# One graph layer on one core: fewer input transfers, a count matrix that begins elsewhere, three banks for the turned tiles, and new orders of work

## Chip, core and metric

The kernel runs on one core of a Trainium2 chip. Its time is in device microseconds (us), the median of several executions; less is better. The core's engines run side by side and wait for each other through semaphores: TensorE (PE in the rows; its weight loads are PEld), VectorE (DVE), ScalarE (ACT), GpSimd (POOL) and SyncE (SP), which here only issues transfers. ACT issues some transfers too. SP and ACT have a DMA queue each, and both queues are served by the same 16 DMA engines.

## What is computed

A graph of 1024 nodes with 512 features each, and 33792 edges given as `src` and `dst`, sorted by `dst`. Two layers with a residual:

```python
h = relu(layernorm(x))
q, k, v = h @ Wq + bq, h @ Wk + bk, h @ Wv + bv
a = q @ k.T / sqrt(512)
a = a * adj + (1 - adj) * -1e6              # adj[src, dst] = 1
x = x + softmax(a) @ v
h = relu(layernorm(x))
agg = segment_sum(h[src], dst) / max(degree(dst), 1)
return x + alpha * (agg @ W.T + b)
```

## The kernel before

**Products.** Everything in float32 is split in a high and a low part in the matmul's own 32-bit format, and a product is three passes: high by high, high by low, low by high. One matmul has 128 rows and 512 columns. ACT copies a PSUM bank out as the high part and DVE subtracts it from the bank, which gives the low part.

**The stages.** (1) `Mk` and `M`: M = Wq Wk^T, from the raw weights, since q k^T = h M h^T and some vectors. (2) `T`: the rows of h are turned (transposed), tiles 0 to 3 by PE through a PSUM bank, tiles 4 to 7 by DVE (`turn`) and two trips through DRAM. (3) `G`: M times turned h, eight products of 12 matmuls in four groups of 512 nodes (G0 to G3 for the first half of the nodes, G4 to G7 for the second), and `V`: h Wv, eight products. (4) `scores`, softmax and attention for eight row tiles. (5) `aggregate`: the normed rows times the count matrix A. (6) the last product with W (`wt`).

**The count matrix.** A[src, dst] holds how often each edge occurs. It is made by "counts": 33 batches of 8 groups of 128 edges. DVE makes two one-hot tiles for a batch (`ohL`, `ohW`: step `o` of its order), PE multiplies them in 8 small matmuls (step `c`), ACT copies the sum out of the bank as `stage` (step `k`), POOL adds it to A at a column read from `col_i` (step `add`). Before them the edge lists are loaded (`src_i`, `dst_i`, and `mid_i`, the middle `dst` of each batch, sent to all partitions) and turned into keys by DVE and ACT. A lies in SBUF as eight rows per partition, each `PITCH` = 20 + 1024 + 20 words long, so that a row of counts begins 80 bytes into its pitch of 4256 bytes.

**What sets the order.** The first 82 us are written out by hand in four strings, one per engine (`PE_ORDER`, `ACT_ORDER`, `DVE_ORDER`, `POOL_ORDER`). An engine does its steps strictly in that order; what it waits for is in the code of each step. Names in the strings: `sum`, `sq`, `rows` are the sum, the square sum and the norm with relu of a row tile on ACT; `mean`, `norm` are the small steps of POOL between them; `M`, `T`, `G`, `V` are the product on PE, its high part on ACT and its low part on DVE; `gsum`, `usum`, `dot` are vector products with the biases on DVE; `bb` is a product of biases; `wv` splits Wv. The number behind a name is the tile; behind `c` and `o` it is how many batches.

**Waits that matter here.** A count of batch q waits on PE for its one-hot tiles and for the stage copy k of batch q-2. DVE's one-hot tiles of batch q wait until PE has used those of batch q-3. Product number i (M0 to M3, G0 to G3, V0 to V3, then V4 V5 V6 G4 G5 G6 V7 G7) goes to bank 2 + i % 4 and waits for the low part of product i-4. T0 to T3 all go to bank 6, so that each waits for the low part of the one before it. G0 waits for the high parts of T0 to T3 and M0 to M3, and in the middle of its 12 matmuls for their low parts. ACT's copy of V(n) waits for DVE's `dot`(n).

**The lines.** In the rows L912 is a G or V product on PE, L979 is M, L972 is Mk, L956 is T, L923 is a count; L515 is `sum`, L518 `sq`, L497 `rows`, L539 `k`, L546 the high part of M, L532 of T on ACT; L629 and L633 are the one-hot tiles, L698 the low part of T, L724 of G on DVE; L901 to L903 are the three passes of scores, attention and the last product; L1063 is `aggregate`. L440 is `add` on POOL. After the product G7 PE goes on with the scores, and its order is the same from there on.

**Transfers at the start.** SP issues, in this order: the first and second part of Wq's first slice, `mid_i`, `src_i`, the second slices of Wq and Wk, x tiles 0 and 1, x tiles 2 and 3, the rest. ACT issues the two parts of Wk's first slice, `dst_i`, the two biases, alpha.

Of the kernel before, what the change touches and what calls it, by code (L numbers as in the profile page):

```python
# [36 lines left out]
P = 128  # L37
# [25 lines left out]
PAD = 20  # L63
# [4 lines left out]
def window(u):  # L68
# [4 lines left out]
assert LEFT <= PAD and SPAN - LEFT <= PAD and NT * SPAN <= 512  # L73
# [18 lines left out]
DVE_ORDER = ("o3 bb o4 M0 o2 T0 o1 M1 T1 o2 T2 M2 M3 o1 T3 gsum o1 usum wv0 turn4 wv1 G0 o1 G1 dot0 o2 turn5 G2 o1 dot1 o1 "
             "turn6 G3 T4 V0 dot2 o1 V1 turn7 dot3 V2 T5 o1 dot4 o1 T6 V3 o2 T7 dot5 V4 o3 dot6 V5 o2 V6 o3 dot7 G4 o1 G5 G6 "
             "V7 G7")
POOL_ORDER = ("mean0 add0 norm0 add1 mean1 add2 norm1 add3 add4 add5 add6 add7 mean2 add8 add9 norm2 mean3 norm3 add10 add11 "
              "add12 add13 add14 add15 add16 add17 add18 add19 add20 add21 add22 add23 add24 add25 add26 add27 add28 add29 "
              "add30 add31 add32")
TURNED = 4
WARM = 6
# [22 lines left out]
def gnn_kernel(nc, x_d, src_d, dst_d, mid_d, wqT_d, wkT_d, wk_d, wq_d, bqrow_d, bkrow_d, u_d, turned_d, rows_d, wv_d, wT_d, bq_d, bk_d, bv_d, b_d, alpha_d, out_d):  # L122
    with ExitStack() as ctx:
# [23 lines left out]
        r_hT, r_G, r_V = (region(32 * KB) for _ in range(3))  # L147
        r_A = region(NT * PITCH * 4)
# [60 lines left out]
        mid_i, col_i = (place(n, [P, NB], I32, r_W1 + 15 * KB + 512 + 256 * i) for i, n in enumerate(("mid_i", "col_i")))  # L209
# [33 lines left out]
        alpha = small("alpha", [P, 1], F32)  # L243
# [11 lines left out]
        ld_edges, ld_mid, ld_wv, ld_wt = (sem(n) for n in ("ld_edges", "ld_mid", "ld_wv", "ld_wt"))  # L255
# [125 lines left out]
        def _(pool):  # L381
# [103 lines left out]
        def _(act):  # L485
            act.dma_start(wk_raw[:, 0, 0:2 * P], wkT_d[0:P, 0:2 * P]).then_inc(ld_wk_first, 16)
            act.dma_start(wk_raw[:, 0, 2 * P:D], wkT_d[0:P, 2 * P:D]).then_inc(ld_wk[0], 16)
            act.dma_start(dst_i[:, :], dst_d).then_inc(ld_edges, 16)
            act.dma_start(bqk[:, 0, :], bq_d).then_inc(ld_bqk, 16)
            act.dma_start(bqk[:, 1, :], bk_d).then_inc(ld_bqk, 16)  # L490
            act.dma_start(alpha[:, :], alpha_d.partition_broadcast(P)).then_inc(ld_b, 16)
# [19 lines left out]
            for step, n in ACT_STEPS:  # L511
# [82 lines left out]
        def _(dve):  # L594
# [8 lines left out]
            def edge_keys():  # L603
# [3 lines left out]
                dve.wait_ge(ld_mid, 16)  # L607
                link(nc.vector.tensor_tensor(win0[:, :, :], rel_i[:, :, :], bcast(mid_i[:, :], 2, BATCH), ALU.add))
# [549 lines left out]
```

## Time and profile before

| | us |
|---|---|
| median of 3 runs | 225.2 (224.81 to 226.13) |
| the profiled execution, its own time | 225.79 |
| its span in the trace | 224.0 |
| PE busy | 216.5 (97% of the span) |
| DVE busy | 167.0 |
| POOL busy | 97.9 |
| ACT busy | 84.5 |
| first score matmul starts at | 81.58 |

The profile page gives an engine's busy time, the granted TensorE clock, and the chain of work that ended last, followed back from the end. The timeline gives the instructions of an engine in order of time, merged where they repeat, with the idle time ahead of one and what ended it. Idle time of an engine that is not the bottleneck costs nothing by itself.

### The profile page before, as it was taken

How to read it: one execution, taken by the hardware profiler on the slowest of the kernel's cores; microseconds unless marked ns; L12 is line 12 of the kernel's file. 1: busy time of each engine (PE TensorE's matmuls, PEld its weight loads, DVE VectorE, ACT ScalarE, POOL GpSimd, SP SyncE). 2: the span in 40 equal slices, each digit the busy share in tenths (PEclk: the TensorE clock that was granted, in tenths of full speed). 3: DMA queues.
4: the chain of work that ended last, by engine and by line, in shares of the span. 5: the costliest groups of instructions: out<-in, count | busy, mean ns of one | idle time of the engine just before them, and what ended most of it. 6: DMA issues, size and time to landing. Idle time of an engine off the chain costs nothing.

```text
span 224.0 us, 3321 instructions
## 1 busy us (share of the span) xinstructions
PE 216.5 (97%) x1140; PEld 172.0 (77%) x1140; DVE 167.0 (75%) x273; ACT 84.5 (38%) x160; POOL 97.9 (44%) x126
## 2 busy tenths in 40 slices
PE   8899799999999999999999999999999999999995
PEld 6456578677877788887888888888888888888884
DVE  6788999699999934877999999997764852262223
ACT  3289998554436230143136232341243211340000
POOL 8533665605344539991218366553654215000000
PEclk9999999999999999999999999999999999999999
DMA  5899500534300011344453525323206000002222
GB/s 147 303 394 396 223 1 0 97 94 136 70 31 1 3 44 51 97 133 148 106 178 94 148 65 166 92 96 100 89 3 187 0 0 0 3 3 93 94 94 94
DMA packets 15938, 22.81 MB, mean 102 GB/s; under 512 B 2224, under 2 KB 9392, under 8 KB 15792
## 3 DMA queue, kind: packets, MB, share of 16 engines
q1 hardware_dynamic: 15056, 22.18, 31.3%
q10 hardware_dynamic: 864, 0.40, 0.7%
q8 instruction: 10, 0.16, 0.3%
q14 instruction: 8, 0.07, 0.1%
HBM read 15.23 MB, written 7.34 MB: 101 GB/s over the span
## 4 chain that ended last, share of the span: by engine, by line
PE 79%; DVE 10%; DMA 7%; ACT 1%; issue 1%; SPq 1%; POOLq 0%; DVEq 0%
PE bank L901 16%; PE bank L903 16%; PE bank L902 16%; PE bank L1063 13%; PE bank L912 11%; DMA xs<-in_x 4%; PE bank L923 3%; DVE ohL L629 2%; PE bank L979 2%; DMA u_sb<-u_dram 2%; DVE g_scr L667 2%; DVE ohW L633 1%; DVE uh L676 1%; DMA u_dram<-u_col 1%; DVE hT_lo L698 1%
## 5 line engine op out<-in xcount | busy, mean ns | idle before, releaser
L440 POOL TENSOR_TENSOR A<-A,stage 128x296 f16 x33 | 26.2, 793 | 29.3 <-ACT stage L539 25.7
L1063 PE MATMUL bank<-A,h_lo 128*128 128x512 f32 x64 | 25.3, 396 | 0.0
L1063 PE MATMUL bank<-A,h_hi 128*128 128x512 f32 x64 | 25.2, 394 | 0.0
L901 PE MATMUL bank<-V_hi,pT_hi 128*128 128x512 f32 x64 | 25.0, 391 | 0.0
L902 PE MATMUL bank<-V_lo,pT_hi 128*128 128x512 f32 x64 | 24.9, 390 | 0.0
L903 PE MATMUL bank<-V_hi,pT_lo 128*128 128x512 f32 x64 | 24.9, 389 | 0.0
L901 PE MATMUL bank<-hT_hi,GT_hi 128*128 128x512 f32 x64 | 24.9, 389 | 0.0
L902 PE MATMUL bank<-hT_lo,GT_hi 128*128 128x512 f32 x64 | 24.9, 389 | 0.0
L903 PE MATMUL bank<-hT_hi,GT_lo 128*128 128x512 f32 x64 | 24.9, 389 | 0.0
L629 DVE TENSOR_TENSOR ohL<-bank,lo_b 128x1024 bf16<-128x1024 bf16 x33 | 22.5, 681 | 0.9 <-PE bank L923 0.8
L497 ACT ACTIVATE h2f<-xs,nmr,rstd 128x512 f32<-128x512 f32 x8 | 6.5, 816 | 36.6 <-POOL nmr L419 36.6
L568 ACT ACTIVATE pr<-pr,negmax 128x1024 f32<-128x1024 f32 x8 | 9.2, 1154 | 28.7 <-DVE negmax L831 28.7
L883 DVE SCALAR_TENSOR_TENSOR o_sb<-bank,rdeg,xs 128x512 f32<-128x512 f32 (+1 forms) x9 | 6.2, 692 | 14.6 <-PE bank L903 14.6
L809 DVE TENSOR_REDUCE dsum<-A 128x128 fp32r<-128x1024 f32 x8 | 17.0, 2126 | 0.0
L417 POOL TENSOR_SCALAR var_e<-mv 128x1 f32<-128x1 f32 x8 | 2.7, 335 | 32.3 <-DVE mv L640 32.3
L923 PEld LDWEIGHTS bank<-ohW,ohL 128*128 128x128 bf16 x264 | 11.3, 105 | 5.7 <-issue 3.5
L539 ACT ACTIVATE stage<-bank 128x296 f16<-128x296 f32 x33 | 12.6, 412 | 7.3 <-PE bank L923 7.3
L633 DVE TENSOR_TENSOR ohW<-bank,key_b 128x576 bf16<-128x576 bf16 x33 | 14.7, 446 | 0.0
L460 POOL TENSOR_SCALAR pr<-pr,negc 128x1024 f32<-128x1024 f32 x8 | 11.9, 1492 | 5.6 <-DVE turned L838 5.3
L1063 PEld LDWEIGHTS bank<-A,h_lo 128*128 128x128 f32 x64 | 12.0, 188 | 2.9
L1063 PEld LDWEIGHTS bank<-A,h_hi 128*128 128x128 f32 x64 | 12.0, 188 | 2.8
L901 PEld LDWEIGHTS bank<-V_hi,pT_hi 128*128 128x128 f32 x64 | 12.0, 188 | 2.8 <-DVE pT_lo L816 0.3
(138 smaller groups left out, 499.8 us busy)
## 6 DMA issues: line engine op xcount, KB each, us to landing
turned_dram<-turned SPq DMA_DIRECT2D x32, 128.0 KB, 2.3
pT_f<-turned_dram SPq DMA_DIRECT2D x8, 512.0 KB, 3.3
xs<-in_x SPq DMA_DIRECT2D x4, 512.0 KB, 9.1
out_dram<-o_sb SPq DMA_DIRECT2D x7, 256.0 KB, 2.0
wv_raw<-in_wv SPq DMA_DIRECT2D x1, 1024.0 KB, 12.3
wk_rows<-in_wk SPq DMA_DIRECT2D x1, 1024.0 KB, 13.2
wq_rows<-in_wq SPq DMA_DIRECT2D x1, 1024.0 KB, 12.3
rows_dram<-rows_tn SPq DMA_DIRECT2D x16, 64.0 KB, 1.9
```

The source lines that it names most:

```text
L440: nc.gpsimd.tensor_tensor(part, f(part), stage[q % STAGES][:, :, :], ALU.add).then_inc(added, 1)
L460: nc.gpsimd.tensor_scalar(pr[i % 2][:, :], pr[i % 2][:, :], 0.0, negc[:, i:i + 1], ALU.mult, ALU.add).then_inc(filled, 1)
L539: nc.scalar.activation(stage[n % STAGES][:, :, :].rearrange("p h d -> p (h d)"), bank[n % 2][:, 0:NT * SPAN], ACT.Copy).then_inc(count_kep ...
L629: nc.vector.tensor_tensor(ohL[:, q % RING, :, :].rearrange("p b (m two) -> p b m two", two=2), bcast(ps_iotaL.rearrange("p (m two) -> p m ...
L633: nc.vector.tensor_tensor(ohW[:, q % RING, :, 0:row].rearrange("p b (m two) -> p b m two", two=2), bcast(ps_iotaW.rearrange("p (m two) -> ...
L809: nc.vector.tensor_reduce(dsum[:, i * P:(i + 1) * P], A_f[:, :, i * P:(i + 1) * P].rearrange("p h d -> p d h"), AX.X, ALU.add).then_inc(de ...
L901: mm(out, lhs[0][a], rhs[0][b], start=(first and k == 0), stop=False)
L902: mm(out, lhs[0][a], rhs[1][b], start=False, stop=False)
L903: last = mm(out, lhs[1][a], rhs[0][b], start=False, stop=(final and k == len(pairs) - 1))
L912: last = mm(out, lhs[a], rhs[b], start=(first and k == 0), stop=(final and k == len(pairs) - 1))
L923: last = mm(out, ohL[:, q % RING, u, :], ohW[:, q % RING, u, :].rearrange("p (h d) -> p h d", h=NT), start=(u == 0), stop=(u == BATCH - 1) ...
L1063: last = mm(bank[AGG_BANK[n]][:, :], h2[hl][:, h, m * P:(m + 1) * P], A[:, h, half * HALF:(half + 1) * HALF], start=(h == 0 and hl == 0), ...
```

## The change

Four things are changed, and no arithmetic:

1. **Transfers.** `src_i`, `dst_i` and `mid_i` become one tile `edges_i` of 561 words per partition, loaded by one transfer, third in ACT's queue. The biases and alpha become one tile `vecs` of 9 words per partition, loaded by one transfer, fourth in ACT's queue. SP issues two transfers less ahead of the second slices of the weights and of x; ACT issues two less. All steps that waited for the middle targets alone now wait for the whole edge tile.
2. **Where A begins.** `PAD` is 24 in place of 20, `PITCH` is 4288 bytes in place of 4256, and A is pushed forward so that each row of counts begins at a multiple of 64 bytes. SBUF before A stays where it was. The allocation's addresses show that before the change A began at a multiple of 64 and its rows of counts at 16 or 48 bytes past one; all the tiles behind A (`xs`, `wv`, `M`, `pT`, `pr`, `wt`) began at a multiple of 64. After the change the rows of counts begin at a multiple of 64 and all the tiles behind A 32 bytes past one. Several small tiles move into free room behind the one-hot tiles.
3. **Turned tiles.** T0 and T2 go to bank 6, T1 to bank 2, T3 to bank 3. T1 waits for the low part of M0, T3 for that of M1, T2 for the low part of T0. The products 4 and 5 (G0, G1), which use banks 2 and 3 next, wait for the low parts of T1 and T3.
4. **Orders.** All four strings are new.

```diff
-PAD = 20
+PAD = 24
...
-PE_ORDER = ("Mk0 Mk1 bb c3 M0 c2 M1 T0 c1 M2 c1 T1 c1 M3 c1 T2 c1 T3 c2 G0 G1 c1 G2 G3 c1 V0 c1 V1 c2 V2 c2 V3 c1 V4 V5 c2 "
-            "V6 c2 G4 c3 G5 c2 G6 c2 V7 c2 G7")
+PE_ORDER = ("Mk0 Mk1 c3 M0 c1 bb M1 c1 T0 c1 M2 c2 M3 c1 T1 T2 c1 T3 G0 c2 G1 c1 G2 G3 c2 V0 c1 V1 V2 c2 V3 c2 V4 c2 V5 c1 "
+            "V6 c2 G4 c1 G5 c2 G6 c2 V7 c1 G7 c2")
...
+T_BANK = (6, 2, 6, 3)
...
+        at[0] += (-(at[0] + PAD * 4)) % 64
         r_A = region(NT * PITCH * 4)
...
-                    sp.dma_start(mid_i[:, :], mid_d.partition_broadcast(P)).then_inc(ld_mid, 16)
-                    sp.dma_start(src_i[:, :], src_d).then_inc(ld_edges, 16)
...
-            act.dma_start(dst_i[:, :], dst_d).then_inc(ld_edges, 16)
-            act.dma_start(bqk[:, 0, :], bq_d).then_inc(ld_bqk, 16)
-            act.dma_start(bqk[:, 1, :], bk_d).then_inc(ld_bqk, 16)
-            act.dma_start(alpha[:, :], alpha_d.partition_broadcast(P)).then_inc(ld_b, 16)
+            act.dma_start(edges_i[:, :], edges_d).then_inc(ld_edges, 16)
+            act.dma_start(vecs[:, :], vecs_d).then_inc(ld_bqk, 16)
...
-                dve.wait_ge(ld_mid, 16)
-                link(nc.vector.tensor_tensor(win0[:, :, :], rel_i[:, :, :], bcast(mid_i[:, :], 2, BATCH), ALU.add))
+                dve.wait_ge(ld_edges, 16)
+                link(nc.vector.tensor_tensor(win0[:, :, :], rel_i[:, :, :], bcast(mid_i, 2, BATCH), ALU.add))
...
-                    if n >= 1:
-                        pe.wait_ge(hT_lo, n)
+                    if n == 2:
+                        pe.wait_ge(hT_lo, 1)
+                    if n % 2:
+                        pe.wait_ge(proj_lo, n // 2 + 1)
...
+                    if i in (4, 5):
+                        pe.wait_ge(hT_lo, 2 * (i - 3))
```

PE, from the second count group to G0. The names: `ident,h` is a turned tile, `wk_raw,wq_raw` is M, `ohW,ohL` a count (x8 is one batch), `hT_hi,M_hi` is G0. Before:

```order
L923 MATMUL bank<-ohW,ohL 128x8x9 x8
L956 MATMUL bank<-ident,h_71 128x128 x4
L923 MATMUL bank<-ohW,ohL 128x8x9 x8
L979 MATMUL bank<-wk_raw,wq_raw 128x512 x2
L923 MATMUL bank<-ohW,ohL 128x8x9 x8
L956 MATMUL bank<-ident,h_71 128x128 x4
L923 MATMUL bank<-ohW,ohL 128x8x9 x8
L956 MATMUL bank<-ident,h_71 128x128 x4
L923 MATMUL bank<-ohW,ohL 128x8x9 x16
L912 MATMUL bank<-hT_hi,M_hi 128x512 x4
```

After:

```order
L982 MATMUL bank<-wk_raw,wq_raw 128x512 x2
L924 MATMUL bank<-ohW,ohL 128x8x9 x16
L982 MATMUL bank<-wk_raw,wq_raw 128x512 x2
L924 MATMUL bank<-ohW,ohL 128x8x9 x8
L959 MATMUL bank<-ident,h_71 128x128 x8
L924 MATMUL bank<-ohW,ohL 128x8x9 x8
L959 MATMUL bank<-ident,h_71 128x128 x4
L913 MATMUL bank<-hT_hi,M_hi 128x512 x4
```

T1 stands behind M3 now and right before T2, and the two batches that stood between T3 and G0 stand behind G0.

ACT, from its first sums of x to the second copy out of a count bank (`xsum` is `sum`, `xsq` is `sq`, `stage` is `k`, M_hi the high part of M0). Before:

```order
L515 ACTIVATE h_71,xsum<-xs 128x512 x2
L518 ACTIVATE h_71,xsq<-xs,nmean 128x512
L539 ACTIVATE stage_110<-bank 128x296
L539 ACTIVATE stage_111<-bank 128x296
L518 ACTIVATE h_71,xsq<-xs,nmean 128x512
L539 ACTIVATE stage_112<-bank 128x296
L515 ACTIVATE h_71,xsum<-xs 128x512 x2
L539 ACTIVATE stage_113<-bank 128x296
L546 ACTIVATE M_hi<-bank 128x512
```

After:

```order
L517 ACTIVATE h_71,xsum<-xs 128x512 x3
L541 ACTIVATE stage_110<-bank 128x296
L520 ACTIVATE h_71,xsq<-xs,nmean 128x512 x2
L541 ACTIVATE stage_111<-bank 128x296
L517 ACTIVATE h_71,xsum<-xs 128x512
L548 ACTIVATE M_hi<-bank 128x512
```

The first stage copy stands behind three sums, the third of which needs the second transfer of x; both squares stand behind it.

DVE, from the sums over the weights' rows to its first `dot` (`u_col` is `usum`, `rows_tn` is `turn4`, `wv_lo` the low part of Wv, `c_f` is `dot0`, GT_lo the low part of G0 and so on). Before:

```order
L682 TENSOR_TENSOR wv_lo<-wv_raw,wv_hi 128x1024
L689 STREAM_TRANSPOSE rows_tn_63<-h_71 128x4x4x32
L682 TENSOR_TENSOR wv_lo<-wv_raw,wv_hi 128x1024
L724 SCALAR_TENSOR_TENSOR GT_lo<-bank,g_142,GT_hi 128x4x128
L629 TENSOR_TENSOR ohL<-bank,lo_b 128x1024
L633 TENSOR_TENSOR ohW<-bank,key_b 128x576
L724 SCALAR_TENSOR_TENSOR GT_lo<-bank,g_142,GT_hi 128x4x128
L707 ISA uh_76,c_f<-h_71,u_sb 128x512
```

After:

```order
L725 SCALAR_TENSOR_TENSOR GT_lo<-bank,g_140,GT_hi 128x4x128
L690 STREAM_TRANSPOSE rows_tn_63<-h_71 128x4x4x32
L630 TENSOR_TENSOR ohL<-bank,lo_b 128x1024
L634 TENSOR_TENSOR ohW<-bank,key_b 128x576
L683 TENSOR_TENSOR wv_lo<-wv_raw,wv_hi 128x1024
L630 TENSOR_TENSOR ohL<-bank,lo_b 128x1024
L634 TENSOR_TENSOR ohW<-bank,key_b 128x576
L683 TENSOR_TENSOR wv_lo<-wv_raw,wv_hi 128x1024
L690 STREAM_TRANSPOSE rows_tn_64<-h_71 128x4x4x32
L630 TENSOR_TENSOR ohL<-bank,lo_b 128x1024
L634 TENSOR_TENSOR ohW<-bank,key_b 128x576
L725 SCALAR_TENSOR_TENSOR GT_lo<-bank,g_140,GT_hi 128x4x128 x2
```

The low part of G0 and `turn4` stand ahead of the low parts of Wv, and three batches of one-hot tiles and `turn5` stand ahead of `dot0`.

## Rows read from the trace of the kernel before

**Rows 1.** The page: busy us of each engine, share of the span, instructions.

```profile
PE 216.5 (97%) x1140; PEld 172.0 (77%) x1140; DVE 167.0 (75%) x273; ACT 84.5 (38%) x160; POOL 97.9 (44%) x126
```

**Rows 2.** Waits of PE: who released it; us in total, times, longest.

```profile
PE bank L956 <- DVE hT_lo L698: 1.4, 1, 1.4
PE bank L912 <- DVE GT_lo L724: 1.0, 3, 0.4
...
PE bank L923 <- ACT stage L539: 0.6, 2, 0.3
```

**Rows 3.** The chain that ended last, in order of time: start, us, what.

```profile
11.57 1.34 ACT h L515 x4
...
13.32 0.81 ACT h L518 x2
```

**Rows 4.** By stretch: us; busy PE, PEld, DVE, ACT, POOL; clock, DMA share, GB/s.

```profile
3.90:8.10 4.20, 4.20 (x12) 3.03 (x11) 2.35 (x5) 1.42 (x3) 3.84 (x2) 1.00 0.65 186
8.10:11.50 3.40, 2.74 (x8) 0.98 (x7) 3.30 (x9) 1.59 (x5) 0.85 (x2) 1.00 1.00 384
...
20.00:28.40 8.40, 6.89 (x69) 4.55 (x68) 7.97 (x15) 8.11 (x19) 4.73 (x8) 1.00 0.69 265
```

**Rows 5.** Transfers: KB and us to landing; SP's issues of x, and their landing.

```profile
src_i<-in_src SPq DMA_DIRECT2D x1, 132.0 KB, 6.0
...
3.52 1.43 SPq L324 DMA_DIRECT2D xs<-in_x  x2
...
DMA to landing us min/median/max: 8.0/8.5/8.9
```

**Rows 6.** Timeline of PE: start, us, instructions, idle before them and its releaser.

```profile
9.66 3.67 PE L972 MATMUL bank<-wk_raw,wq_raw 128*128 128x512 f32 x8 [0.66 <-DMA wk_raw<-in_wkT]
...
13.53 0.75 PE L923 MATMUL bank<-ohW,ohL 128*128 128x72 bf16 x16
...
27.47 0.75 PE L923 MATMUL bank<-ohW,ohL 128*128 128x72 bf16 x16
28.36 1.17 PE L912 MATMUL bank<-hT_hi,M_hi 128*128 128x512 f32 x4
...
81.58 0.39 PE L901 MATMUL bank<-hT_hi,GT_hi 128*128 128x512 f32 x1
```

**Rows 7.** Timeline of ACT, same columns.

```profile
14.04 0.70 ACT L539 ACTIVATE stage<-bank 128x296 f16<-128x296 f32 x2
...
17.49 0.59 ACT L546 ACTIVATE M_hi<-bank 128x512 fp32r<-128x512 f32 x1
17.97 0.81 ACT L497 ACTIVATE h<-xs,nmr,rstd 128x512 f32<-128x512 f32 x1
```

**Rows 8.** Timeline of DVE, same columns.

```profile
7.08 0.43 DVE L608 TENSOR_TENSOR win<-rel_i,mid_i 128x264 f32<-128x264 int32 x1 [1.79 <-DMA mid_i<-in_mid]
...
10.38 0.45 DVE L633 TENSOR_TENSOR ohW<-bank,key_b 128x576 bf16<-128x576 bf16 x1
...
29.53 0.68 DVE L667 CUSTOM_DVE_ANT_0 g_scr<-wk_rows,bq_row 128x512 f32<-128x512 f32 x1
...
33.15 0.68 DVE L629 TENSOR_TENSOR ohL<-bank,lo_b 128x1024 bf16<-128x1024 bf16 x1
...
36.94 1.22 DVE L682 TENSOR_TENSOR wv_lo<-wv_raw,wv_hi 128x1024 fp32r<-128x1024 f32 x1
...
43.86 0.69 DVE L707 CUSTOM_DVE_ANT_0 uh<-h,u_sb 128x512 f32<-128x512 f32 x1 [1.69 <-DMA u_sb<-u_dram]
```

**Rows 9.** The chain again: a V product after a count, attention, aggregate.

```profile
61.07 2.82 PE bank L912 x12
...
163.57 11.18 PE bank L1063 x48
...
175.21 0.23 PE bank L901
...
180.65 18.62 PE bank L1063 x80
```

More of the change, by code:

```diff
@@ L70, in window @@
     return STEP * u
-assert LEFT <= PAD and SPAN - LEFT <= PAD and NT * SPAN <= 512
+assert PITCH % 16 == 0 and LEFT <= PAD and SPAN - LEFT <= PAD and NT * SPAN <= 512
 assert P * (SPAN // APART + 1) * (WIN // STEP + 1) < EXACT
-PE_ORDER = ("Mk0 Mk1 bb c3 M0 c2 M1 T0 c1 M2 c1 T1 c1 M3 c1 T2 c1 T3 c2 G0 G1 c1 G2 G3 c1 V0 c1 V1 c2 V2 c2 V3 c1 V4 V5 c2 "
-            "V6 c2 G4 c3 G5 c2 G6 c2 V7 c2 G7")
-ACT_ORDER = ("sum0 sum1 sq0 k0 k1 sq1 k2 sum2 sum3 k3 M0 rows0 k4 rows1 T0 sq2 sq3 k5 M1 T1 k6 rows2 k7 M2 k8 T2 rows3 M3 k9 "
-             "T3 sum4 sum5 wv0 sq4 k10 sq5 wv1 sum6 sum7 sq6 rows4 sq7 rows5 G0 k11 k12 G1 rows6 G2 k13 k14 rows7 T4 G3 V0 "
-             "V1 k15 k16 V2 k17 k18 k19 T5 V3 T6 V4 k20 k21 T7 k22 k23 V5 k24 V6 G4 k25 k26 G5 k27 k28 G6 k29 k30 V7 k31 G7 "
+PE_ORDER = ("Mk0 Mk1 c3 M0 c1 bb M1 c1 T0 c1 M2 c2 M3 c1 T1 T2 c1 T3 G0 c2 G1 c1 G2 G3 c2 V0 c1 V1 V2 c2 V3 c2 V4 c2 V5 c1 "
+            "V6 c2 G4 c1 G5 c2 G6 c2 V7 c1 G7 c2")
+ACT_ORDER = ("sum0 sum1 sum2 k0 sq0 sq1 k1 sum3 M0 k2 k3 rows0 rows1 M1 T0 k4 sq2 k5 sq3 k6 M2 sum4 k7 M3 rows2 rows3 T1 T2 "
+             "T3 sum5 sq4 k8 k9 sq5 k10 wv0 k11 G0 sum6 sum7 rows4 k12 rows5 wv1 G1 k13 k14 G2 sq6 sq7 T4 rows6 G3 k15 T5 V0 "
+             "rows7 V1 k16 k17 k18 k19 V2 T6 k20 k21 V3 k22 T7 k23 k24 V4 V5 k25 k26 V6 k27 k28 G4 k29 G5 G6 k30 V7 k31 G7 "
              "k32")
[L92 to L95, printed above, removed]
+DVE_ORDER = ("o6 M0 bb o2 T0 o1 M1 o3 M2 M3 T1 T2 T3 o1 gsum usum G0 turn4 o1 wv0 o1 wv1 turn5 o1 G1 G2 dot0 o2 T4 turn6 o1 "
+             "G3 dot1 dot2 V0 o1 V1 turn7 o3 T5 dot3 V2 V3 T6 o3 T7 dot4 dot5 V4 o1 V5 o3 dot6 V6 o1 G4 G5 o1 dot7 o1 G6 V7 "
+             "G7")
+POOL_ORDER = ("mean0 norm0 mean1 add0 add1 add2 norm1 add3 add4 mean2 add5 add6 add7 norm2 add8 add9 mean3 add10 add11 norm3 "
               "add12 add13 add14 add15 add16 add17 add18 add19 add20 add21 add22 add23 add24 add25 add26 add27 add28 add29 "
@@ L208, in gnn_kernel @@
                  for i in range(STAGES)]
-        mid_i, col_i = (place(n, [P, NB], I32, r_W1 + 15 * KB + 512 + 256 * i) for i, n in enumerate(("mid_i", "col_i")))
+        col_i = place("col_i", [P, NB], I32, r_W1 + 15 * KB + 512)
         past_w = place("past_w", [P, 1], F32, r_W1 + 15 * KB + 992)
@@ L242, in gnn_kernel @@
         deg, deg_g, rdeg = (small(n, [P, NT], F32) for n in ("deg", "deg_g", "rdeg"))
-        alpha = small("alpha", [P, 1], F32)
         dbad = small("dbad", [P, 2], F32)
@@ L427, in _ @@
             nc.gpsimd.memset(f(A_wide[:, NT // 2:NT, :]), 0.0).then_inc(cleared, 1)
-            pool.wait_ge(ld_mid, 16)
-            link(nc.gpsimd.tensor_scalar(col_i[:, :], mid_i[:, :], N - 1, PAD - LEFT, ALU.min, ALU.add))
+            pool.wait_ge(ld_edges, 16)
+            link(nc.gpsimd.tensor_scalar(col_i[:, :], mid_i, N - 1, PAD - LEFT, ALU.min, ALU.add))
             def add_batch(q):
@@ L1134 @@
         "x": _np.asarray(inputs["x"]),
-        "src": columns(inputs["src"]), "dst": columns(inputs["dst"]), "mid": _np.asarray(inputs["dst"])[P * MID::P * BATCH],
+        "edges": _np.concatenate([columns(inputs["src"]), columns(inputs["dst"]),
+                                  _np.tile(_np.asarray(inputs["dst"])[P * MID::P * BATCH], (P, 1))], axis=1),
         "wqT": _np.asarray(inputs["L0_gnn_Wq"]).T, "wkT": _np.asarray(inputs["L0_gnn_Wk"]).T,
@@ L1139 @@
         "wv": _np.asarray(inputs["L0_gnn_Wv"]), "wT": _np.asarray(inputs["L1_gnn_W"]).T,
-        "bq": columns(inputs["L0_gnn_bq"]), "bk": columns(inputs["L0_gnn_bk"]),
+        "vecs": _np.concatenate([columns(inputs["L0_gnn_bq"]), columns(inputs["L0_gnn_bk"]),
+                                 _np.tile(_np.asarray(inputs["L1_gnn_alpha"]).reshape(1), (P, 1))], axis=1),
         "bv": _np.asarray(inputs["L0_gnn_bv"]), "b": _np.asarray(inputs["L1_gnn_b"]),
-        "alpha": _np.asarray(inputs["L1_gnn_alpha"]).reshape(1),
     }
```

60 lines of the change are left out of this document (32 added, 28 removed).

## The prediction

> **What bounds the kernel now.** I read the busy times first [rows 1]: PE is busy for 216.5 of 224.0 us, so at a fixed amount of PE work all that can be won is the 7.5 us in which it stands, and whatever makes single matmuls shorter. The waits of PE come next [rows 2, 6]: 1.4 us of T3 for the low part of T2 (they share bank 6), 1.0 us of three V products for low parts of G, 0.6 us of counts for stage copies, 0.7 us of the last Mk for weights. That is 3.7 us, all ahead of the first score matmul at 81.58; most of the rest lies at the very start and in the last stores. Then the chain of work [rows 3]: it goes through ACT's sums of x from 11.57 on, right behind the landing of x (issued at 3.52, landed 8.0 later [rows 5]), so the first stretch is set by data and by ACT, not by PE alone. The stretches agree: from 20.0 to 28.4 ACT is busy for 8.11 of 8.40 us, PE for 6.89 [rows 4]. Last the rows of the aggregate [rows 9], for the second item of the change.
>
> **Part 1, the transfers.** From 3.9 to 8.1 the DMA engines move 186 GB/s, and from 8.1 on 384 [rows 4]. In the slow stretch they work on the edge lists, the middle targets, the biases and alpha, in rows of 1056, 132, 16 and 4 bytes, next to the second slices of the weights. Its 4.2 us moved 0.78 MB, which take 2.0 us at 384 GB/s. The change keeps the bytes, puts two transfers (256 rows of 2244 and 36 bytes) in the place of six (768 rows), and issues x 0.95 us sooner, as SP has two issues less ahead of it. The gain in the landing of everything behind lies between 0 (the stretch is slow for another reason) and 2.2 us; I take 1.2. What that is worth: (a) The last Mk loses its wait. PE is gapless from 3.9 to 8.1 [rows 4], so the most that can come is the 0.66 us and a refill, 0.8; `bb` moves behind M0 too, 0.4 us, so the first count starts at 12.35 in place of 13.53 [rows 6]. (b) The keys. DVE began them with `mid_i` at 7.08 and had the first one-hot pair at 10.83 [rows 8], 3.75 us later. The one tile must land by 8.6 to serve a count at 12.35. The last of the three pieces landed at 2.1 + 6.0 = 8.1 [rows 5], so I take no cost. The bounds are 0 and 2.0 us, if the tile landed at 10.6 for having twice the bytes of a single list.
>
> The Trainium skill, page "DMA: Bandwidth & Descriptors", section on queues, rings and completion order, says that each DMA engine takes turns between the queues that have work for it. By that rule the big edge tile in ACT's queue runs in turns with the weights in SP's and holds them up by its own 0.29 MB, 0.75 us at 384 GB/s, which speaks against my 1.2 us; the weights would still land no later than before, since those bytes lay ahead of them already.
>
> **Part 2, the orders up to G0.** ACT is the bound, so I add up its queue from the first stage copy k0 to the high part of T3 at the spacing of its steps: k 0.30, M or T copy 0.48, `rows` 0.72 [rows 7], square 0.81, sum 0.67 [rows 3]. Before: 10 k, 3 squares, 2 sums, 8 copies, 4 `rows` = 3.0 + 2.4 + 1.3 + 3.8 + 2.9 = 13.4, and it took from 14.04 to just ahead of G0 at 28.36 [rows 6], so 0.8 was gaps. After: 8 k, 4 squares, 2 sums, 8 copies, 4 `rows` = 2.4 + 3.2 + 1.3 + 3.8 + 2.9 = 13.6; with the same gaps 14.4. k0 follows the first count: 12.35 + 0.28 + 0.2 = 12.85, if x tiles 2 and 3, which `sum2` ahead of it needs, have landed by 12.2 (before: issued at 4.0, landed 8.9 later, 12.9 [rows 5]). So T3's high part is done at 27.2 and G0 starts at 27.3, 1.05 sooner. But two batches of counts that ran in the shadow of ACT's T3 (the row at 27.47 [rows 6]) now stand behind G0: 0.65 us. Net 0.4. The bank change by itself would give the 1.4 us of T3's wait; here it doesn't, since T2 now waits some 0.7 us for `rows2` and G0 some 0.9 us for T3's high part. With ACT full, that is the old wait under new names.
>
> **Part 3, the orders from G0 to the scores.** DVE is next: it stands 1.69 us at `dot0` for `u_sb`, and `gsum` takes 3.6 us, a batch 0.97, `usum` 2.85, a half of Wv 1.15 [rows 8]; a pass over 512 columns, a `turn` too, is 0.65. In the new order: T3's low part at 28.0, batch, `gsum`, `usum`, G0 at 36.1; `turn4`, batch, half, batch, half 41.0; `turn5`, batch 42.6; G1 43.3, G2 43.9; `dot0`, two batches, T4, `turn6`, batch, G3 at 49.4. PE with 2.73 us a product, 2.82 behind a count [rows 9] and 0.29 a batch asks for them at V0 40.0, V1 43.1, V2 46.1, V3 49.4. So the waits for G's low parts shrink from 1.0 us to 0.2, two of the four being tight; one of the counts' two waits of 0.3 us goes as well. What waits in the new order later (V4's copy on ACT behind two stage copies, G4's behind k28) comes a good 0.5 us ahead of its reader. At the end two batches stand behind G7: the last additions to A, which the masks need, come 0.65 us later after G7, but so do the scores. Gain of the part: 0.8 + 0.3 = 1.1; with another 0.2 from DVE's regained slack, which covers the short waits that the list leaves out, 1.3. Sum of parts 1 to 3: 1.7 us. Its bounds: 0.3 (the loads come no sooner, both tight places are missed) and 2.4 (x lands 2 us sooner, ACT's gaps close).
>
> **Part 4, where A begins.** The 48 first aggregate matmuls take 11.18 us and the 80 others 18.62, 232.8 ns each; the 24 on V between 175.21 and 180.65 take 226.7 [rows 9]. Both read 512 columns. A's rows are the only moving operand that begins off a multiple of 64 bytes, and the difference, 6.1 ns, over 128 matmuls is 0.78 us to be had. But everything behind A is pushed to 32 bytes past such a multiple, and `wv` and `wt` are moving operands: 96 matmuls of V, 96 of the last product. If 32 bytes cost what 16 and 48 cost, this loses 192 x 6.1 = 1.17 us. No row has an operand at 32. The size of the step speaks a little for the loss: at 226.7 / 512 = 0.443 ns a column, 6.1 ns are 14 columns or 55 bytes, nearer to a piece of 64 bytes than of 32. The sum of this part is between -0.8 and +0.4, and I take -0.1, nearer to the loss.
>
> The Trainium skill, page "SBUF — State Buffer", section "Specifications (TRN2)", gives lines of 16 bytes. A's rows began at multiples of 16 already, so by that rule neither gain nor loss would come, and the sum would be that of parts 1 to 3 alone.
>
> **Sum.** 225.79 (the profiled execution: span 224.0 and 1.79 around it) - 1.7 - 0.1 = 224.0. That execution lies 0.6 above the median of its runs, so on the median's scale 225.2 - 1.8 = 223.4.
>
> **The rivals.**
> (A) The loads come no sooner: x tiles 2 and 3 land at 12.9, k0 waits behind `sum2` until 13.5 and Mk keeps its wait. G0 starts at 28.0, part 2 becomes a loss of 0.3: 225.2 - 1.0 - 0.1 = 224.1. For it: the same bytes pass the same engines. Against: rate and row size fall together.
> (B) The tight places are missed, at T2, G0, V1 and V3 by 0.2 to 0.3 us each: 224.3. For it: durations of one execution, added up over 60 steps. Against: ACT and DVE had small gaps before too, which are in the sum.
> (C) The shift costs nothing and A's rows are cured: 225.2 - 1.7 - 0.8 = 222.7, or 222.2 with more of x's landing.
> (D) Where A begins does nothing, neither way; the 6.1 ns belong to the aggregate, whose bank changes after every second matmul: 225.2 - 1.7 = 223.5. Only single rows would show it.
> (E) Slower. k0 stands behind `sum2`, so every us by which x tiles 2 and 3 land after 12.2 moves k0, all of ACT's queue, T3 and G0 by one, and no free bank helps. The gain is gone from a landing at 14.0, and the kernel is slower by over 0.5% from 15.1; a landing at 15.5 gives 226.7. For it: ACT is busy throughout [rows 4]. Against: x would have to land 2.6 us later than it does, behind as many bytes.
>
> **How the numbers follow.** The forecast, with part 4 between -0.3 and +0.4 (D in it), 223.1 to 223.9: 0.50. A or B, 224.0 to 225.0: 0.28. C, 222.0 to 222.8: 0.15. E, above 226.3: 0.07. From 222.2 to 225.0 no more than 0.2 is left out. About 0.5% or 1.1 us is what a measurement of this kernel tells from no change: faster is below 224.1, so C and the forecast, less a bit at its upper edge: 0.63. Within: 0.29. Slower: 0.08.
>
> **What would show it.** Over 250 GB/s from 3.9 to 8.1; no wait in the second Mk; the first count at 12.2 to 12.6; G0 at 27.0 to 27.6 with 0.6 to 1.0 us of idle time ahead of it; no wait of DVE for `u_sb`; the first score matmul at 79.6 to 80.3; 226.7 ns for a matmul on A, and 226.7 or 232.8 for one on `wt`, which decides part 4. The prediction is wrong in its main step if the first score matmul comes after 81.

## The result, and the profile after

The changed kernel takes 226.09 us (median of 14 runs, 225.12 to 226.76) where the kernel before, run beside it, takes 224.81. The ratio on record is 1.0047, 95% interval 1.0026 to 1.0068; this ratio and all ratios below are estimated from the fast runs, to the kernel before on the same chip, and are not the quotients of the medians (here 1.0057). The changed kernel is slower by half a per cent, 2.7 us above the prediction and outside its range.

The page of the kernel after answers to [rows 1]:

```profile
PE 218.1 (97%) x1140; PEld 171.4 (76%) x1140; DVE 168.2 (75%) x273; ACT 84.5 (38%) x160; POOL 96.1 (43%) x126
```

The same 1140 PE instructions are busy for 1.6 us longer, while the early loads moved faster, as was hoped. By stretch, answering to [rows 4] (us; busy PE, PEld, DVE, ACT, POOL; clock, DMA share, GB/s):

```profile
3.90:8.10 4.20, 4.20 (x12) 3.06 (x12) 1.88 (x2) 0.46 (x2) 3.67 (x2) 1.00 0.97 289
```

The slow stretch moves 289 GB/s in place of 186. The waits of PE, answering to [rows 2]:

```profile
PE bank L924 <- DVE ohW L634: 1.0, 2, 0.6
...
PE bank L913 <- ACT hT_hi L534: 0.9, 1, 0.9
```

Its timeline of PE, answering to [rows 6]:

```profile
5.54 6.79 PE L975 MATMUL bank<-wk_raw,wq_raw 128*128 128x256 f32 x16
12.17 0.75 PE L924 MATMUL bank<-ohW,ohL 128*128 128x72 bf16 x16
13.30 0.47 PE L924 MATMUL bank<-ohW,ohL 128*128 128x72 bf16 x8 [0.38 <-DVE ohW L634]
...
24.70 0.66 PE L959 MATMUL bank<-ident,h 128*128 128x128 f32 x4 [0.63 <-ACT h L499]
...
27.06 1.17 PE L913 MATMUL bank<-hT_hi,M_hi 128*128 128x512 f32 x4 [0.94 <-ACT hT_hi L534]
...
40.45 0.47 PE L924 MATMUL bank<-ohW,ohL 128*128 128x72 bf16 x8 [0.61 <-DVE ohW L634]
...
80.47 0.47 PE L902 MATMUL bank<-hT_hi,GT_hi 128*128 128x512 f32 x1
```

Mk has no wait, the first count comes at 12.17, G0 at 27.06 behind 0.94 us of idle time, the first score at 80.47, 1.1 us sooner than in the trace of before. So against that trace the loss lies behind the first score. The chain of work, answering to [rows 3] and [rows 9] (start, us, what):

```profile
1.64 5.91 DMA edges_i<-in_edges
...
7.65 0.49 DVE win L610
...
44.09 5.65 PE bank L913 x24
50.34 2.87 PE bank L913 x12
...
163.55 11.12 PE bank L1068 x48
...
180.72 18.52 PE bank L1068 x80
```

The same stretch of V in the kernel before (a piece of the chain holds the end of its last matmul too, so pieces of the same length are compared):

```profile
54.93 5.54 PE bank L912 x24
```

A product of G or V, which is twelve matmuls, takes 2.87 us where it took 2.82, and the aggregate hardly gained (80 matmuls in 18.52 us for 18.62). The last attention, in the timeline of PE; every third matmul is shown:

```profile
177.76 0.40 PE L902 MATMUL bank<-V_hi,pT_hi 128*128 128x512 f32 x1
...
178.46 0.40 PE L902 MATMUL bank<-V_hi,pT_hi 128*128 128x512 f32 x1
...
179.16 0.40 PE L902 MATMUL bank<-V_hi,pT_hi 128*128 128x512 f32 x1
...
179.86 0.40 PE L902 MATMUL bank<-V_hi,pT_hi 128*128 128x512 f32 x1
```

They are 0.70 us apart, 233 ns a matmul; [rows 9] had 226.7. There the moving operand is V, which the change did not move at all. Only its stationary partner pT went 32 bytes further. From G to the last product every matmul of 512 columns became slower, except those of the scores, and of the aggregate, which was slow already: 96 of G, 96 of V, 192 of the attention, 96 of the last product. At the price of the attention that is 480 x 6.5 ns = 3.1 us. The chain puts G and V nearer to 4.5 ns each (5.65 us for 5.54 over 24), which makes 2.7. My part 4 counted 192 of the 480.

### The profile page after: what moved, and what is told of

It reads as the page before. It is cut to its first block, busy times and chain, and to the rows that moved or that the text cites. A ratio compares the mean times of both kernels' runs of the same rounds, so it can differ in the third digit from the quotient of the medians.

```text
span 224.4 us, 3319 instructions
## 1 busy us (share of the span) xinstructions
PE 218.1 (97%) x1140; PEld 171.4 (76%) x1140; DVE 168.2 (75%) x273; ACT 84.5 (38%) x160; POOL 96.1 (43%) x126
## 4 chain that ended last, share of the span: by engine, by line
PE 83%; DVE 12%; DMA 3%; ACTq 0%; issue 0%; ACT 0%; DVEq 0%
PE bank L902 17%; PE bank L904 16%; PE bank L903 16%; PE bank L913 15%; PE bank L1068 13%; PE bank L924 3%; DVE ohL L630 3%; DMA edges_i<-in_edges 3%; DVE g_scr L668 2%; DVE ohW L634 2%; PE bank L982 2%; DVE uh L677 1%; DVE hT_lo L699 1%; DVE M_lo L721 1%; DVE wv_lo L683 1%; DVE key_b L620 0%
## 5 line engine op out<-in xcount | busy, mean ns | idle before, releaser
L810 DVE TENSOR_REDUCE dsum<-A 128x128 fp32r<-128x1024 f32 x8 | 16.0, 2004 | 0.0
L924 PE MATMUL bank<-ohW,ohL 128*128 128x72 bf16 x264 | 13.6, 208 | 1.0 <-DVE ohW L634 1.0
L903 PEld LDWEIGHTS bank<-V_lo,pT_hi 128*128 128x128 f32 x64 | 12.0, 188 | 2.9
```

The source lines that it names most:

```text
L810: nc.vector.tensor_reduce(dsum[:, i * P:(i + 1) * P], A_f[:, :, i * P:(i + 1) * P].rearrange("p h d -> p d h"), AX.X, ALU.add).then_inc(de ...
L903: mm(out, lhs[0][a], rhs[1][b], start=False, stop=False)
L924: last = mm(out, ohL[:, q % RING, u, :], ohW[:, q % RING, u, :].rearrange("p (h d) -> p h d", h=NT), start=(u == 0), stop=(u == BATCH - 1) ...
```

## The experiments

Addresses follow from the sizes of the regions. hT, G and V are 32 KB each. A was 8 x 1064 x 4 = 34,048 bytes = 133 x 256, so in the kernel before **both operands of every matmul in G, V, scores, attention and last product stood at the same place modulo 256 bytes, and only the rows of A did not**. After, the regions behind A stand 32 bytes off hT, G, V. Besides place, I had three parts to price: transfers, orders with banks, and A.

**Undoing the place in two ways.** e1 moves what is behind A back to multiples of 64; e2 has A as before, and the rest of the change.

```
e1_realigned:  r_A = region(NT * PITCH * 4)
             + at[0] += (-at[0]) % 64
e2_old_a:    - PAD = 24
             + PAD = 20
             - at[0] += (-(at[0] + PAD * 4)) % 64
```

> The changed kernel with the tiles behind the count matrix moved on by 32 more bytes, so that they begin at a multiple of 64 again; nothing else. Theory S (where tiles begin): a matmul one of whose two operands begins 32 bytes past a multiple of 64 takes about 6.6 ns more. In the changed kernel these are the G, V, attention and last products, 96 + 96 + 192 + 96 = 480, 3.2 us. So the time falls by 3.0 to 3.3 us against the changed kernel, to about 0.991 of the kernel before, attention goes back to 226.7 ns a matmul. Rival O (the orders or the transfers cost it): within 0.5 us of the changed kernel, 1.004 of before. Rival C (the matmuls are slower for a reason of the run, such as load on the chip): attention stays at 233.

> As e1_realigned, but the count matrix too lies as before the change (pad of 20 words, rows of counts 16 or 48 bytes past a multiple of 64). So it is the change without its second item. Theory S with the step of my prediction (6.1 ns of A's rows come from where they begin): 0.8 us slower than e1_realigned, aggregate at 232.8 ns against 226.7. What the changed kernel's trace says (231.5 ns with A at 64): 0.15 us slower, 232.8 against 231.5.

e1 took 225.52, ratio 1.0019 (0.9991 to 1.0046): 0.6 us came back where 3.0 to 3.3 were expected. e2 took 224.70, ratio 0.9980 (0.9955 to 1.0004), faster than e1 where I expected it to be slower. In e1's chain:

```profile
43.97 5.59 PE bank L914 x24
...
73.73 2.84 PE bank L914 x12
...
76.88 2.87 PE bank L914 x12
```

and in the last attention in e1's timeline of PE, two matmuls that are twelve apart:

```profile
176.82 0.40 PE L903 MATMUL bank<-V_hi,pT_hi 128*128 128x512 f32 x1
...
179.62 0.40 PE L903 MATMUL bank<-V_hi,pT_hi 128*128 128x512 f32 x1
```

V (43.97) is halfway. The last G at 76.88 is as slow as ever, and so is the attention (2.80 us for twelve, 233 ns each), though every operand of these now begins at a multiple of 64. That refutes the rule by which the prediction and these expectations were reckoned. What e1 did leave is a distance of 64 bytes, modulo 256, between the two operands. This one run also shows the direction to matter at 64: in V the moving operand stands 64 bytes further and the price is half, in G and the attention the stationary one does and the price is full. So a new theory, M in the expectations: **the spacing goes by the distance of the moving from the stationary operand modulo 256 bytes.** It also fits [rows 9]: A's rows, 4256 bytes apart, are never a multiple of 64 from h2 (16 or 48 past one in turn). And it fits that A at its new place gained so little: 4288 bytes put the rows at distances 128, 64, 0 and 192 in turn, and only every fourth is at 0.

**The transfers alone, the orders alone**, both with A as before.

```
e3_transfers: PE_ORDER, ACT_ORDER, DVE_ORDER, POOL_ORDER of before
            - T_BANK = (6, 2, 6, 3)
            + T_BANK = (6, 6, 6, 6)
e4_orders:    orders and banks of after, and the loads of before:
            + act.dma_start(edges_i[:, ET:2 * ET], dst_d)
            + sp.dma_start(edges_i[:, 2 * ET:], mid_d.partition_broadcast(P))
            + sp.dma_start(edges_i[:, 0:ET], src_d)
```

> As e2_old_a, with the four orders and the bank of the turned tiles of the kernel before: the new transfers alone. By my reading the last Mk loses its wait (0.8 us) and x lands 1 us sooner, but T3's wait for the low part of T2 stays: 0.6 to 1.1 us under the kernel before. Rival: it is lost at T3 and at the low parts of G, and the time is that of before within 0.3 us.

> As e2_old_a, with the transfers of the kernel before: the new orders and banks alone. If the orders need the earlier x, as I priced it in rival A (k0 behind sum2), 0.3 to 1.0 us under the kernel before and 0.8 to 1.4 us over e2_old_a. Rival: the orders bring all of it by themselves, and it equals e2_old_a within 0.3 us.

e3: 0.9969 (0.9942 to 0.9996). e4: 1.0037 (1.0011 to 1.0064). The transfers gain about 0.7 us, as expected. The orders, which I had given the larger part of 1.7 us, lose by themselves, where I expected 0.3 to 1.0 us of gain. And e2 against the changed kernel shows where the shift is paid: e2's first score comes at 79.75, 0.7 us sooner than 80.47. G0 accounts for 0.25 of it (26.81 against 27.06). The rest comes in G and V, where PE in both kernels has almost no gap from V0 to the scores. So in the changed kernel part of the loss lies ahead of the first score, where the gain of the loads hides it.

**The shift alone, and a shift by 128.** f1 is the kernel before with one line; h2 is e3 with one line, at a multiple of 64 and of 128.

```
f1_shift32:      r_A = region(NT * PITCH * 4)
               + at[0] += 32
h2_e3_shift128:  r_A = region(NT * PITCH * 4)
               + at[0] += 128
```

> The kernel before with one edit: everything in SBUF behind the count matrix A lies 32 bytes further on (A itself, hT, G and V stay). Nothing else differs, so the front is the front of before. Theory M (the spacing of a pair of products goes by the distance of the moving and the stationary operand modulo 256 bytes): G (stationary M moved), V (moving wv moved), the attention (stationary pT moved) and the last products (moving wt moved) go from 226.7 to about 233 ns each, scores stay at 226.7, the aggregate stays at 232.8. That is some 480 products x 6.5 ns, +3.1 us in the span, and the time about 1.013 of before, less what the attention hides. Rival C (the place costs nothing, the loss of the changed kernel is elsewhere): spacings 226.7 throughout and the time within 0.3% of before. It also gives a second trace of the front of before: the first score at 81.6 again, or sooner if that profiled run (0.6 to 1.0 us above its median) was late in its front.

> The new transfers alone with A in its old place (e3_transfers), and everything behind A 128 bytes further on: a multiple of 64 and of 128, but half of 256. Theory M: G, V, attention and last products near 233 ns, scores 226.7, aggregate 232.8; span about 222.6 + 3.0. Rival (what counts is whether an operand begins on a 64-byte or a 128-byte boundary relative to the others): all at 226.7, span 222.6.

f1 took 227.10, ratio 1.0081 (1.0056 to 1.0106). The chain of f1:

```profile
54.14 5.67 PE bank L913 x24
...
63.87 2.87 PE bank L913 x12
...
164.28 11.16 PE bank L1064 x48
...
181.51 18.59 PE bank L1064 x80
```

h2 ran once (225.64 us), so I use its rows alone. Its chain:

```profile
52.66 5.68 PE bank L913 x24
...
162.82 11.19 PE bank L1064 x48
...
180.05 18.60 PE bank L1064 x80
```

24 matmuls of V take 5.67 and 5.68 us, by 32 bytes and by 128 alike; the aggregate keeps its 232.5. That is what M says of these rows, and a rule by which a multiple of 64 or 128 is enough is excluded. The size came out smaller: 480 slower matmuls are 2.7 to 3.1 us, and f1 lost 1.8; the span of h2 is 223.8, 1.2 over the 222.6 of e3, where I expected 3.0. The waits of PE in f1:

```profile
PE bank L957 <- DVE hT_lo L699: 1.4, 1, 1.4
...
PE bank L924 <- ACT stage L540: 0.6, 2, 0.3
```

No matmul waits for a low part of G any more (1.0 us in [rows 2]), and the first score comes at 81.20. Up to V3 PE waits for the others in the trace of before, and slower matmuls fill those waits. From V3 on it has almost no gap: from its start at 50.79 to the first score f1 takes 30.41 us, and before took 30.00 from 51.58, so here the price is paid, 0.4 us. That f1's first score is sooner all the same comes from its front: the load `u_sb` landed after 3.6 us, and after 4.7 in the trace of before. Behind the first score f1 takes 144.1 us and before 142.4, 1.7 for the 288 matmuls of attention and last product (288 x 6.5 ns = 1.9 us).

**All operands at 32.** e3 with every tile, hT, G, V and A too, 32 bytes further on.

```
j1_all32:  - at = [start + (-start) % 32]
           + at = [start + (-start) % 32 + 32]
```

> The kernel of e3_transfers with every tile in SBUF 32 bytes further on, hT, G and V and A too, so that each operand begins 32 bytes past a multiple of 64 and the distances between them are kept. Theory M (only the distance of the moving from the stationary operand, modulo 256, counts): spacings as in e3_transfers, 226.7 ns everywhere and 232.7 in the aggregate; span 222.6, give or take 0.7 for the landing of the loads. Rival S (an operand that begins at 32 is slow by itself): 233 ns in G, V, scores, attention and last products, span 3 us longer.

j1 ran once too (224.31 us, span 222.5 where 222.6 was expected). Its chain:

```profile
53.51 5.54 PE bank L912 x24
...
162.14 11.17 PE bank L1063 x48
...
179.22 18.62 PE bank L1063 x80
```

These are the numbers of before. An operand at 32 costs nothing as long as its partner is at 32 too.

**A at distance 0.** Rows 4352 = 17 x 256 bytes apart and their counts at the place of h2 modulo 256. This takes 768 bytes more, found by small tiles that move into the gaps between the rows. h4 is e3 with it, h5 is e2 with it, and two more, j3 and j4, have it with the old loads.

```
- PAD = 20
+ PAD = 32
+ USED = 20
+ at[0] += (r_hT - at[0] - PAD * 4) % 256
  r_A = region(NT * PITCH * 4)
+ at[0] += (r_hT - at[0]) % 256
+ holes.extend([r_A + (t * PITCH + PAD + N + 24) * 4, 64] for t in range(NT - 1))
- nc.vector.memset(f(A_wide[:, 0:NT // 2, :]), 0.0)
+ nc.vector.memset(f(A_wide[:, 0:NT // 2, PAD - USED:PAD + N + USED]), 0.0)
```

> The new transfers alone, and the rows of A spaced 4352 bytes with their counts a multiple of 256 bytes from h2, wt, M, wv and pT (small tiles stand in the gaps between the rows; the room behind A moves by 1024 bytes, a multiple of 256; the clearing of A leaves the gaps out). Theory M: all products at 226.7 ns, the aggregate too: 128 x (232.7 - 226.7) = 0.77 us less than e3_transfers: span about 221.8, time about 0.9935 of before. Rival D (the aggregate is slow because it changes banks after each pair): aggregate stays at 232.7 and the time is that of e3_transfers, 0.997. Rival C: nothing changes either.

> The same arrangement of A in the whole changed kernel (new transfers, new orders, three banks). Theory M: 0.77 us less than with the old place of A (e2_old_a, 0.998): time about 0.9945, if the aggregate is what ends last; less if the weights of the last product land late again (in the trace of e2_old_a wt_raw took 6.9 us where it took 5.3 to 5.6 in three others, and PE waited 0.7 for it). If that late landing belongs to the new orders it is seen again and this kernel stays 0.3% behind h4_e3_aligned; if it was chance, this kernel is as fast as h4_e3_aligned or 0.3 to 0.5 us faster, since its first score is sooner.

> The kernel before (old transfers, old orders, one bank) with A's rows at distance 0, the two count tiles packed as in the others: theory M gives 0.77 us less than before, a ratio of 0.9965, and the aggregate at 226.7. With the new transfers on top it was 0.9894; so if the transfers are worth 0.7 us this gives 0.9925 to 0.9965. Rival C: 1.000.

> The new orders and the three banks with old transfers, on the arrangement of j3_before_aligned. With the old place of A the orders alone made 1.0037 of before. Theory W (the orders trade waits and bring nothing by themselves, and the rest of that loss is the late landing of the last weights, 6.7 us where others took 5.3): slower than j3_before_aligned by 0.2 to 0.4%, and wt_raw's landing over 6.5 us in this trace again. Rival (chance): wt_raw lands in 5.3 us, and the ratio is that of j3_before_aligned within 0.2%. If the orders are worth what the prediction gave them (1.1 to 1.7 us), it is 0.5 to 0.8% faster.

The chain of h4:

```profile
53.54 5.54 PE bank L927 x24
...
162.12 10.89 PE bank L1078 x48
...
178.95 18.13 PE bank L1078 x80
```

The aggregate is at 226.7 ns a matmul (18.13 / 80). The bank changes are as before, so they were never the cause. h4 is the best version: 222.97 us, 1.1% under the kernel before and 1.5% under the changed one.

| | A as before | A at distance 0 |
|---|---|---|
| old loads, old orders | 1 | j3: 0.9958 (0.9921 to 0.9996) |
| new loads, old orders | e3: 0.9969 (0.9942 to 0.9996) | h4: 0.9894 (0.9863 to 0.9924) |
| old loads, new orders | e4: 1.0037 (1.0011 to 1.0064) | j4: 0.9979 (0.9937 to 1.0021) |
| new loads, new orders | e2: 0.9980 (0.9955 to 1.0004) | h5: 0.9939 (0.9914 to 0.9964) |

Three chips stand behind this table: e2, e3 and e4 ran on one, h4 and h5 on a second, j3 and j4 on a third, each beside runs of the kernel before. Each part has four pairs here; those of the orders are all within one chip, those of A at distance 0 are across chips but for j3. A single difference hardly exceeds its own error. By my estimate from the widths of the intervals the mean of four is good to about 0.2%: the new loads are worth -0.31, -0.57, -0.64 and -0.40%, mean -0.5% or 1.1 us; A at distance 0 -0.42, -0.75, -0.58, -0.41%, mean -0.5% or 1.2 us, where 128 x 6.1 ns gave 0.8 (the traces have 0.85: from the first score to the end of the span 142.4 us in before and e3, 141.5 in j3 and h4); the new orders with their banks +0.37, +0.11, +0.21, +0.45%, mean +0.3% or 0.6 us, the wrong way each time. With the shift (after against e2, +0.67%) this makes the result: -0.5 + 0.3 + 0.7 = +0.5%.

**The banks alone**, on h4.

```
j2_banks:  - T_BANK = (6, 6, 6, 6)
           + T_BANK = (6, 2, 6, 3)
           - if n >= 1: pe.wait_ge(hT_lo, n)
           + if n == 2: pe.wait_ge(hT_lo, 1)
           + if n % 2: pe.wait_ge(proj_lo, n // 2 + 1)
             (projections)
           + if i in (4, 5): pe.wait_ge(hT_lo, 2 * (i - 3))
```

> h4_e3_aligned (new transfers, old orders, A's rows at distance 0) with the turned tiles on banks 6, 2, 6, 3 and the waits that go with it, nothing else. The wait of T3 for the low part of T2 is 1.36 us there. If nothing is queued behind it that comes late, PE gains up to 1.36 us and G0 starts at about 26.1: time 0.983 to 0.985 of before. Rival: G0 waits for the high part of T3 on ACT, which is busy throughout: PE's wait moves from T3 to G0, the gain is 0 to 0.3 us, time 0.988 to 0.990. Third case: T3's copy on ACT comes sooner in the queue but DVE's low parts, gsum and usum set V's products as before: G0 sooner, first score not.

0.9936 (0.9903 to 0.9968), no faster than h4 (0.9894, on another chip) and above all that I expected (0.983 to 0.990). Its G0 comes at 27.15 and its first score at 80.04, against 27.46 and 80.20 in h4. Its waits of PE:

```profile
PE bank L973 <- ACT h L513: 1.1, 1, 1.1
...
PE bank L1082 <- DVE xs L867: 0.6, 1, 0.6
```

T3's wait of 1.4 us for the low part of T2 became one of 1.1 us for ACT's norm of its own rows. The new orders do the same. PE's waits in j3 (old orders):

```profile
PE bank L976 <- DVE hT_lo L718: 1.4, 1, 1.4
PE bank L992 <- DMA wk_raw<-in_wkT: 1.1, 1, 1.1
...
PE bank L943 <- ACT stage L559: 0.6, 2, 0.3
PE bank L932 <- DVE GT_lo L744: 0.4, 1, 0.4
```

and in j4, which differs by the new orders and banks alone:

```profile
PE bank L932 <- ACT hT_hi L552: 1.0, 1, 1.0
PE bank L943 <- DVE ohW L653: 0.8, 1, 0.8
PE bank L978 <- ACT h L517: 0.6, 1, 0.6
PE bank L994 <- DMA wk_raw<-in_wkT: 0.3, 1, 0.3
PE bank L943 <- ACT stage L559: 0.3, 1, 0.3
```

The timelines of PE put the start of G0 at 27.84 and of the first score at 80.06 in j3, and here at 27.42 and 80.26 in j4:

```profile
27.42 1.17 PE L932 MATMUL bank<-hT_hi,M_hi 128*128 128x512 f32 x4 [0.95 <-ACT hT_hi L552]
...
80.26 0.48 PE L921 MATMUL bank<-hT_hi,GT_hi 128*128 128x512 f32 x1
```

G0 comes 0.4 us sooner and the first score 0.2 later: from G0 on, the new orders do two more batches of counts (0.65) and have the wait of 0.8 for a one-hot pair, at the count ahead of V0 (40.80), against 0.3 and 0.4 us of waits gone. That adds up to 0.3 later, near the 0.2 seen.

h5 against h4 is the same pair with the new loads. Its first score comes at 80.69 against 80.20, and its counts wait:

```profile
PE bank L938 <- DVE ohW L648: 1.3, 2, 0.8
```

The other row of j2, for `xs` in the aggregate, is seen in e2 too (0.7) and smaller in e4 (0.4). In these three the load of the last weights, issued when the last attention weights are done, landed after 6.6, 6.9 and 6.7 us; in the nine other runs and in the two kernels of the study after 5.1 to 5.6. All three have the new banks, but so have e1, h5, j4 and the changed kernel, in which the load landed in time. ACT in e2:

```profile
172.75 1.92 ACT L575 ACTIVATE wt_hi<-wt_raw 128x2048 fp32r<-128x2048 f32 x1 [1.61 <-DMA wt_raw<-in_wT]
```

The expectations of h5 and j4 set this apart from the orders. With the new orders their loads landed after 5.1 and 5.3 us, and both kernels are still slower than h4 and j3, by 0.45 and 0.21%. So the late landing is not what makes the orders lose. As single traces show it, it may be chance; what causes it stays open.

## Why the prediction was wrong, step by step

**The step that failed is part 4.** It took -0.1 us with an outer bound of +0.4; the place of A and of what is behind it cost 1.5 us (after 1.0047, e2 0.9980). Two things in it were wrong. It took the price for a property of the moving operand's own address, so it counted only `wv` and `wt` as movers. G, where the stationary M moved, and the attention, where the stationary pT did, were left out, and the attention has the most matmuls and no slack. And it read [rows 9] as "A is off a multiple of 64" when those rows fit "A is off its partner, modulo 256" as well. Of its bounds, the -0.8 supposed that a multiple of 64 cures A's rows; it brought one row in four to distance 0. The working held in one respect, the price: a matmul of the attention, last product or aggregate at the wrong distance costs 6 to 7 ns, at 32 bytes as at 16, and one of V some 5. `wt` came at 233 ns, which by my own sign decides this part for the loss. The Trainium skill ("SBUF — State Buffer", "Specifications (TRN2)") gives lines of 16 bytes. What I concluded from it, that neither gain nor loss would come, does not agree with f1, which moved tiles by 32 bytes and lost 0.8%.

**Parts 2 and 3 failed in their worth.** Nearly every place in the changed kernel came as worked out: G0 predicted at 27.3 and seen at 27.06, its wait 0.9 and seen 0.94, T2's 0.7 and seen 0.63, DVE's wait for `u_sb` gone, the first score at 79.75 in e2 (79.6 to 80.3 predicted; 80.47 in the changed kernel, with its slower G and V). Yet parts 1 to 3, 1.7 us in the sum, came to 0.45 us in e2 (0.2%), or 0.5 by the means above. The term that was mis-sized is the worth of the orders, and two things show in it. First, all places were counted from a first score at 81.58, in an execution that turned out 1.0 us above its median of 224.81. f1 and j3 have the same loads and orders. First count, G0 and first score come 0.3, 0.3 and 0.4 us sooner in f1, though its G and V are slower, and 0.5, 0.5 and 1.5 us sooner in j3. Against j3's first score, 80.06, e2's is 0.3 sooner and not 1.8. So most of the gain that I saw in the front was lateness of one execution. Its largest piece is the wait of DVE for `u_sb`, 1.69 us in [rows 8], behind a load that took 4.7 us; with the same DVE order the load took 3.2 to 3.8 us in f1, e3, h4, j1 and j3, and DVE waited 0.5 to 1.0. In j3:

```profile
42.12 0.69 DVE L727 CUSTOM_DVE_ANT_0 uh<-h,u_sb 128x512 f32<-128x512 f32 x1 [0.47 <-DMA u_sb<-u_dram]
```

PE's waits for low parts of G, of which I wanted 0.8 us back, were 1.0 us in before alone and 0 in f1, 0.4 in j3 and h4, 0.5 in e3. I had let the gains include it, and then took 0.6 off again to come to the scale of the median. Second, part 2 saw that PE's wait came back under new names, and part 3 did not: the batches ahead of V0 have a wait of 0.6 to 0.8 for a one-hot pair of their own, which my list of DVE's steps had on time. Pair against pair, the orders lose 0.6 us; the traces of j3 and j4 account for 0.2 of it, and the rest stays open.

**Part 1 held in its worth, not in every step.** The rate in the slow stretch rose, the first count came at 12.17, and the transfers are worth 1.1 us, near the 1.2 I gave the landing. With the old orders the first count came at 13.53, 13.24 and 13.03 with the old loads (before, f1, j3), and at 12.35 and 12.32 with the new (e3, h4). But the wait of Mk, gone in the changed kernel, is 1.0 us in e3 and 0.9 in h4, where before had 0.7. And the keys, which I took as free, were not: DVE began them at 7.65 in place of 7.08, the third batch waited 0.38 us for its one-hot pair (the row at 13.30), and the chain that ended last in the changed kernel and in e2 begins with the load of the edge tile. The Trainium skill ("DMA: Bandwidth & Descriptors", section on queues, rings and completion order) states that each DMA engine takes turns between the queues. The 0.75 us that I worked out from it did not show as a loss: in the stretch in which it would act, more bytes moved. No run tests the turns by themselves.

Of the rivals, E had the right sign and the wrong mechanism: x landed sooner, not later. D is refuted by h4: the bank changes cost nothing. C had the price of the shift at zero. B's tight place came at 40.45 and was 0.6 us wide. A slower kernel by over 0.5% got 0.08, no change within 0.5% got 0.29, and the result lies at the border of the two; no rival let the shift reach the attention. The prediction was to be wrong in its main step if the first score came after 81. It came at 80.47; that sign could show neither the slower attention nor the late front of the trace from which it was set.

## What to carry to other kernels

Before a tile is moved in SBUF, write down the address of both operands of each matmul modulo 256 bytes: here equal addresses gave 226.7 ns for 512 columns and nearly all other distances tried 232 to 234, except 64 bytes with the moving operand further on, which lay between. A size that happens to be a multiple of 256, as A's was, holds such an arrangement together with nothing in the code to say so; a change of it by 32 bytes slowed matmuls far behind it. Price a change of order from the waits that it leaves, against more than one execution of the front.

## What the runs showed that I had not expected

- The spacing of matmuls goes by the distance between operands: 0 gives 226.7 ns (before, e2, e3, j1, h4), and 32 (after, f1) and 128 (h2) about 233, whether the moving operand was shifted (`wv` of V, `wt`) or the stationary one (pT of the attention). At 64, which one run tried (e1), it depends on the direction: 5.59 us for 24 of V, where the moving operand is further on, but 2.87 for 12 of G and 233 ns in the attention, where the stationary one is. The cause inside the chip is open.
- A slower matmul can be free where its engine waits for the others anyway. In f1 that holds for G0 to G3 and V0 to V2, 84 of the 480; the other 108 of G and V cost 0.4 us.
- DVE's sum over A's rows, which reads with the pitch of A as its stride, is faster at 4352 bytes: 1971 ns in h4 and 2126 before (4256 bytes). DVE isn't the bound there. Whether it adds to the worth of A at distance 0 was not tested.

```profile
L824 DVE TENSOR_REDUCE dsum<-A 128x128 fp32r<-128x1024 f32 x8 | 15.8, 1971 | 0.0
```
